# A two-pass attention kernel: two channel quarters of the logits in hi and lo, the scaling shared by POOL and ACT, 22 attn slots, three turn banks

### What does this kernel compute?

```python
# x: (16, 64, 64, 512) fp32; v = groupnorm(x), 32 groups of 16 channels, per image
v = (g - mean(g)) / sqrt(var(g) + 1e-5)
q = einsum('bhwc,dc->bhwd', v, Wq) + bq
attn = einsum('bnc,kc->bnk', q.reshape(b, h * w, c), Mk)      # K = 128
attn = softmax(attn, axis=1)                                  # over the 4096 tokens of an image
attn = attn / (1e-9 + attn.sum(axis=2, keepdims=True))
out = einsum('bnk,ck->bnc', attn, Mv) + bv
out = (out - out.mean((0, 1))) * rsqrt(out.var((0, 1)) + 1e-5) * gamma + beta   # over all images
out = out.reshape(v.shape) + v
result = x + where(out > 0, out, 0.2 * out)
```

### What does the change do?

One more quarter of the logits goes from fp32 to hi and lo (XSPLIT 2), and the lags from the logits on grow by one step. The scaling of the exponentials is done by POOL for tiles 1, 3 and 4 of each batch and by ACT for the five others, with both last batches treated apart. The scaled weights are made in two steps: ACT makes the hi parts and, a step later, the two fp32 quarters; POOL makes the two upper quarters and from them the lo parts. The turned tiles use three PSUM banks after the last transpose instead of two, and attn of the second pass has 22 slots instead of 8, four of them in the stage buffer. The first constant of the second pass is spread in a PSUM area of its own, ahead of the channel side, and POOL scales x of tile 1 before it adds the first constant.

```diff
@@ -18,18 +18,20 @@
 LAG_XSPLIT = 9
-LAG_LOGITS = 10
-LAG_EXP = 11
-LAG_PROBS = 18
-LAG_TURN = 19
-LAG_NORM = 20
-LAG_GRAM = 21
-XSPLIT = 1
+LAG_LOGITS = 11
+LAG_EXP = 12
+LAG_PROBS = 19
+LAG_TURN = 20
+LAG_NORM = 21
+LAG_GRAM = 22
+XSPLIT = 2
 STAGE = 3
 SOFT = 11
 ATTN_SLOTS = 3
 X_SLOTS = 12
-A2_SLOTS = 8
+
+A2_MAIN = 18
+A2_SLOTS = A2_MAIN + 4
 HL_SLOTS = 4
...
@@ -285,8 +289,8 @@
         def turn_bank(n):
-            late = n + LAG_TURN - NS - 2
-            return ps[:, 1, :] if late >= 0 and late % 2 == 0 else turn_b
+            k = n + LAG_TURN - NS - 2
+            return (ps[:, 1, :], ps[:, 2, :], turn_b)[k % 3] if k >= 0 else turn_b
...
@@ -301,9 +305,21 @@
+        def scaled_by_pool(n):
+
+            return n >= NS - SB or (n < NS - 2 * SB and n % SB in (1, 3, 4))
+
         def attn_done(n):
             return (attn_ready, n + 1) if late(n) is None else (attn_ready_act, late(n) + 1)
+
+        def T_p(b):
+
+            return misc[:, CC:2 * CC] if b == 0 else aux_b[:, CC:2 * CC]
+
+        def attn2_slot(n):
+            q = n % A2_SLOTS
+            return attn2[:, q, :] if q < A2_MAIN else stage[:, 2, (q - A2_MAIN) * 4 * K:(q - A2_MAIN + 1) * 4 * K]
...
@@ -338,7 +354,7 @@
                     for i in range(HL_SLOTS):
-                        sp.dma_start(attn2[:, i, :], attn_dram[i]).then_inc(attn2_loaded[i], 16)
+                        sp.dma_start(attn2_slot(i), attn_dram[i]).then_inc(attn2_loaded[i], 16)
                 n = s + STAGE
...
@@ -352,9 +368,13 @@
             sp.dma_start(MvC[:, :, :], Mv.rearrange("(c p) k -> p c k", p=P)).then_inc(mv2_loaded, 16)
-            for i in range(HL_SLOTS, A2_SLOTS):
-                sp.dma_start(attn2[:, i, :], attn_dram[i]).then_inc(attn2_loaded[i], 16)
+            for i in range(HL_SLOTS, A2_MAIN):
+                sp.dma_start(attn2_slot(i), attn_dram[i]).then_inc(attn2_loaded[i], 16)
+
             sp.wait_ge(late_spilled, 16 * LATE_ATTN)
+            sp.wait_ge(gram_done, NS)
+            for i in range(A2_MAIN, A2_SLOTS):
+                sp.dma_start(attn2_slot(i), attn_dram[i]).then_inc(attn2_loaded[i], 16)
...
@@ -413,16 +433,11 @@
-                if b is not None:
-                    pool.wait_ge(weights_scaled, b + 1)
-                    pool.tensor_tensor(A_hl[:, b % 2, 1, :, :], ATs[:, b % 2, CH - XSPLIT:CH, :], A_hl[:, b % 2, 0, :, :],
-                                       ALU.subtract).then_inc(weights_lo, 1)
-
                 n = tile_at(s, LAG_PROBS)
-                if n is not None and not NS - 2 * SB <= n < NS - SB:
+                if n is not None and scaled_by_pool(n):
                     q = n % SOFT
                     pool.wait_ge(fscale_ready, n // SB + 1)
-                    if n == NS - SB:
+                    if n >= 1:
                         pool.wait_ge(probs_ready, n)
...
@@ -434,6 +449,19 @@
                         .then_inc(x_lo_ready, 1)
+
+                b = batch_at(s, 2)
+                if b is not None:
+                    pool.wait_ge(rstd_ready, b + 1)
+                    pool.tensor_tensor(ATs[:, b % 2, CH - XSPLIT:CH, :], AT[:, CH - XSPLIT:CH, :],
+                                       rstd[:, b, CH - XSPLIT:CH].unsqueeze(2).to_broadcast([P, XSPLIT, K]), ALU.mult)\
+                        .then_inc(weights_upper, 1)
+                b = batch_at(s, 3)
+                if b is not None:
+                    pool.wait_ge(weights_hi, b + 1)
+                    pool.wait_ge(weights_upper, b + 1)
+                    pool.tensor_tensor(A_hl[:, b % 2, 1, :, :], ATs[:, b % 2, CH - XSPLIT:CH, :], A_hl[:, b % 2, 0, :, :],
+                                       ALU.subtract).then_inc(weights_lo, 1)
...
@@ -471,8 +499,10 @@
                                ALU.mult).then_inc(MvT2_ready, 1)
+            scale_x(1)
             add_constant(0)
-            for i in range(1, NS):
+            add_constant(1)
+            for i in range(2, NS):
                 scale_x(i)
...
@@ -573,7 +603,7 @@
                         pe.wait_ge(xt_copied, 2 * NS)
-                        pe.wait_ge(*attn_done(n - 2))
+                        pe.wait_ge(*attn_done(n - 3))
                     elif n >= 1:
...
@@ -621,7 +651,7 @@
                     pe.wait_ge(rstd_ready, B)
-                    pe.wait_ge(xt_copied, 2 * NS)
+                    pe.wait_ge(*attn_done(NS - 1))
                 else:
...
@@ -633,10 +663,9 @@
                     pe.wait_ge(bn_self, 8)
-                    pe.wait_ge(Wc_lo_ready, 1)
                 pe.wait_ge(r_bc_ready, b + 1)
                 for c in range(CM):
-                    mm = pe.transpose(aux_b[:, CC + c * P:CC + (c + 1) * P], Tcol[:, b, CM + c:CM + c + 1].to_broadcast([P, P]),
+                    mm = pe.transpose(T_p(b)[:, c * P:(c + 1) * P], Tcol[:, b, CM + c:CM + c + 1].to_broadcast([P, P]),
                                       ident[:, :])
...
@@ -715,8 +744,8 @@
             token_weights()
+            spread_constant(0)
             channel_side(0)
-            spread_constant(0)
...
@@ -772,11 +801,14 @@
                         act.wait_ge(logits_ready, SB * (b - 1))
-                    for c in range(CH):
-                        act.activation(ATs[:, b % 2, c, :], AT[:, c, :], ACT.Identity, scale=rstd[:, b, c:c + 1])
                     for c in range(XSPLIT):
                         ins = act.activation(A_hl[:, b % 2, 0, c, :], AT[:, CH - XSPLIT + c, :], ACT.Identity,
                                              scale=rstd[:, b, CH - XSPLIT + c:CH - XSPLIT + c + 1])
+                    ins.then_inc(weights_hi, 1)
+                b = batch_at(s, 3)
+                if b is not None:
+                    for c in range(CH - XSPLIT):
+                        ins = act.activation(ATs[:, b % 2, c, :], AT[:, c, :], ACT.Identity, scale=rstd[:, b, c:c + 1])
                     ins.then_inc(weights_scaled, 1)
...
@@ -786,10 +818,11 @@
                        .then_inc(fscale_ready, 1)
-                if n is not None and NS - 2 * SB <= n < NS - SB:
+                if n is not None and not scaled_by_pool(n):
                     q = n % SOFT
                     act.wait_ge(fscale_ready, n // SB + 1)
-                    act.wait_ge(probs_ready, n)
+                    if n >= 1:
+                        act.wait_ge(probs_ready, n)
                     act.activation(soft[:, q, :], soft[:, q, :], ACT.Identity, scale=fscale[:, n // SB % 2, n % SB:n % SB + 1])\
...
@@ -955,9 +988,9 @@
                     dve.wait_ge(tsum_e_ready, n + 1)
-                    if late(n) is not None and late(n) >= 2:
-                        dve.wait_ge(attn_ready_act, late(n) - 1)
-                    dve.reciprocal(tinv[:, n % 2, :], tsum_e[:, :]).then_inc(tinv_ready, 1)
+                    if late(n) is not None and late(n) >= 3:
+                        dve.wait_ge(attn_ready_act, late(n) - 2)
+                    dve.reciprocal(tinv[:, n % 3, :], tsum_e[:, :]).then_inc(tinv_ready, 1)
                     dve.wait_ge(tinv_ready, n + 1)
...
@@ -983,6 +1016,12 @@
+                if s == NS - SB + LAG_PROBS:
+                    dve.tensor_tensor(gstd[:, :, :], var_e[:, :, :], rstd[:, :, :], ALU.mult).then_inc(bn_self, 1)
+                    dve.wait_ge(attn_added, NS - LATE_ATTN)
+                    dve.tensor_reduce(acc_sum[:, :], attn_acc[:, :].rearrange("p (t k) -> p k t", t=4), AX.X, ALU.add)\
+                       .then_inc(acc_summed, 1)
+
                 if s < NS:
```

More of the change, by code:

```diff
@@ L106, in gated_attention_kernel @@
         tjunk = sb("tjunk", [P, 1])
-        tinv = sb("tinv", [P, 2, 4])
+        tinv = sb("tinv", [P, 3, 4])
         mcol = sb("mcol", [P, 1])
@@ L130, in gated_attention_kernel @@
             A_hl = sb1("A_hl", [P, 2, 2, XSPLIT, K], F32R)
-        attn2 = sb("attn2", [P, A2_SLOTS, 4 * K])
+        attn2 = sb("attn2", [P, A2_MAIN, 4 * K])
         attnT_hi = sb("attnT_hi", [P, 3, ST], F32R)
@@ L200, in gated_attention_kernel @@
         weights_scaled = sem("weights_scaled")
+        weights_hi = sem("weights_hi")
+        weights_upper = sem("weights_upper")
         weights_lo = sem("weights_lo")
@@ L374, in _ @@
                         sp.wait_ge(attnT_ready, n - A2_SLOTS + 1)
-                        sp.dma_start(attn2[:, q, :], attn_dram[n]).then_inc(attn2_loaded[q], 16)
+                        sp.dma_start(attn2_slot(n), attn_dram[n]).then_inc(attn2_loaded[q], 16)
             for q in range(X_SLOTS):
@@ L647, in turn_attn @@
                 for t in range(4):
-                    mm = pe.transpose(turn2_b[:, t * P:(t + 1) * P], attn2[:, i % A2_SLOTS, t * K:(t + 1) * K], ident[:, :])
+                    mm = pe.transpose(turn2_b[:, t * P:(t + 1) * P], attn2_slot(i)[:, t * K:(t + 1) * K], ident[:, :])
                 mm.then_inc(attnT_ready, 1)
@@ L804, in _ @@
                         ins = act.activation(attn_late[:, late(n), t, 0:K], tb[:, t * K:(t + 1) * K], ACT.Identity,
-                                             scale=tinv[:, n % 2, t:t + 1])
```

(5 more changed lines are left out.)

### What does the profiler show before the change?

The page is one execution under the profiler, slowest core; times in us unless marked ns, Lnnn a source line. Parts: engine busy times, 40 slices in busy tenths (PEclk is TensorE's granted clock), DMA queues, the critical chain, the costliest instruction groups (busy, mean ns, idle before and its releaser), DMA issues.

```text
span 1542.3 us, 26927 instructions
## 1 busy us (share of the span) xinstructions
PE 1476.1 (96%) x9491; PEld 1207.8 (78%) x9491; DVE 1243.3 (81%) x2276; ACT 948.3 (61%) x1611; POOL 1168.6 (76%) x780
## 2 busy tenths in 40 slices
PE   6999999999999999999998999999999999999997
PEld 6677777777777777777667999988888888888886
DVE  6778888888888888888766888888778877788776
ACT  4666665666666666666555666665555555555554
POOL 0257777777777777777765999988888888888886
PEclk9999999999999999999999999999999999999999
DMA  9656666666666656666575999999999999999997
GB/s 355 220 206 220 214 215 215 220 213 212 224 208 226 215 208 226 215 211 217 194 265 167 357 422 422 423 423 422 423 423 424 423 423 423 423 424 423 419 421 294
DMA packets 98276, 473.36 MB, mean 307 GB/s; under 512 B 10320, under 2 KB 16992, under 8 KB 48992
## 3 DMA queue, kind: packets, MB, share of 16 engines
q1 hardware_dynamic: 98144, 471.65, 79.3%
HBM read 303.83 MB, written 167.77 MB: 306 GB/s over the span
## 4 chain that ended last, share of the span: by engine, by line
PE 61%; SPq 18%; DMA 15%; DVE 3%; issue 1%; ACT 1%; POOL 1%; POOLq 0%; DVEq 0%; ACTq 0%
PE ps L555 21%; DMA attn<-attn_spill 15%; PE ps L524 14%; SPq L370 7%; PE ps L562 6%; SPq L365 5%; SPq L375 5%; PE ps L580 4%; PE ps L588 3%; PE ps L670 2%; PE ps L682 2%; PE ps L648 1%; PE ps L659 1%; PE ps L692 1%; PE ps L661 1%
## 5 line engine op out<-in xcount | busy, mean ns | idle before, releaser
L452 POOL TENSOR_TENSOR stage<-ring,r_bc 128x1024 f32<-128x1024 f32 x128 | 303.7, 2372 | 96.0 <-DVE ps L1097 80.8
L990 DVE BATCH_NORM_STATS2 bnst<-ring 128x6 f32<-128x512 f32 x512 | 316.0, 679 | 56.5 <-ACT ring L767 56.5
L555 PE MATMUL ps<-ring,ATs 128*128 128x512 f32 x768 | 354.0, 597 | 0.6 <-ACT soft L754 0.5
L460 POOL TENSOR_TENSOR stage<-stage,T_bc 128x1024 f32<-128x1024 f32 x128 | 307.7, 2404 | 15.2 <-ACT T_bc L839 4.2
L1103 DVE TENSOR_TENSOR ring<-ps,ring 128x1024 f32<-128x1024 f32 x256 | 301.5, 1219 | 3.2 <-ACT ps L860 1.4
L1097 DVE TENSOR_TENSOR ps<-ps,stage 128x512 f32<-128x512 f32 x256 | 177.3, 698 | 132.4 <-PE ps L661 113.3
L767 ACT ACTIVATE ring<-ps 128x1024 f32<-128x1024 f32 x256 | 248.1, 1021 | 54.8 <-PE ps L524 54.0
L524 PE MATMUL ps<-ident,stage 128*128 128x128 f32 x2048 | 246.5, 274 | 10.6 <-DMA stage<-in_x_dram 9.3
L854 ACT ACTIVATE stage<-ps,Tcol,rstd 128x512 f32<-128x512 f32 x256 | 188.3, 780 | 111.0 <-PE ps L694 110.9
L524 PEld LDWEIGHTS ps<-ident,stage 128*128 128x128 f32 x2048 | 228.3, 141 | 12.8 <-issue 5.7
L555 PEld LDWEIGHTS ps<-ring,ATs 128*128 128x128 f32 x768 | 136.0, 190 | 124.0 <-issue 122.4
(11 more groups left out here) (137 smaller groups left out, 2596.9 us busy)
## 6 DMA issues: line engine op xcount, KB each, us to landing
stage<-in_x_dram SPq DMA_DIRECT2D x128, 1024.0 KB, 5.1
ring<-in_x_dram SPq DMA_DIRECT2D x128, 1024.0 KB, 21.4
out_dram<-ring SPq DMA_DIRECT2D x128, 1024.0 KB, 21.4
attn<-attn_spill SPq DMA_DIRECT2D x128, 256.0 KB, 20.5
attn_spill<-attn SPq DMA_DIRECT2D x117, 256.0 KB, 2.2
attn_spill<-stage SPq DMA_DIRECT2D x11, 256.0 KB, 3.5
ring<-in_L_conv_Wq_dram SPq DMA_DIRECT2D x1, 1024.0 KB, 8.2
ring<-in_L_conv_Mk_dram SPq DMA_DIRECT2D x1, 256.0 KB, 5.0
```

What stands on the lines that cost most here:

```text
L452: pool.tensor_tensor(xr[:, i % 2, :, :], xt, r_bc[:, b % 2, :].unsqueeze(1).to_broadcast([P, 4, CC]), ALU.mult).then_inc(xr_scaled, 1)
L460: pool.tensor_tensor(xr[:, i % 2, :, :], xr[:, i % 2, :, :], T_bc[:, b % 2, :].unsqueeze(1).to_broadcast([P, 4, CC]), ALU.add).then_inc(xr ...
L555: pe.matmul(bank, ATs[:, par, c, :], ring[:, n % X_SLOTS, c * ST:(c + 1) * ST], start=(c == 0), stop=False, skip_group_check=True)
L990: ins = dve.bn_stats(bnst[:, s // SB % 2, c, s % SB, :], ring[:, s % X_SLOTS, c * ST:(c + 1) * ST])
```

### How long did it take before?

| | before |
|---|---|
| median time | 1544.4 us |
| profiled execution, its span | 1544.07 us, 1542.3 us |
| PE, DVE, ACT, POOL busy, share of the span | 96%, 81%, 61%, 76% |
| 100 to 400 us (first pass), busy of PE, DVE, ACT, POOL | 300.00, 255.13, 196.80, 228.03 us |
| 800 to 830 us (between the passes), GB/s in each 10 us | 198, 281, 114 |
| 830 to 850 us, GB/s in each 10 us | 38, 233 |
| chain at 829 us: POOL adds the constant, scales x of tile 1, adds the constant | 2.35, 2.37, 2.40 us |
| granted TensorE clock, 100 to 780 us | 1.00 |

### What happened to the run time?

Faster: a run takes 1.5% less time than it did.

The changed kernel took 1521.97 us (median of 4 runs, 1519.03 to 1523.73) against 1544.83 us of the kernel before on the same chip: ratio 0.9848, 95% interval 0.9832 to 0.9864. The forecast was 1517 us, in a range of 1507 to 1530.

What follows compares the result with a forecast made beforehand. The prediction took TensorE to bound the first pass and DMA the second. Its terms, 20.5 + 5 + 8 - 5 - 1.5 = 27 us less, gave 1517 us, range 1507 to 1530.

Steps and rivals of the forecast that it cites:

- 20.5 us, from 0.16 us for each of 128 tiles: First pass, TensorE: moving one more quarter to hi and lo takes 0.16 us off each of 128 tiles, 20.5 us.
- Forecast were 8 us: Second pass, bound by DMA: with 22 attn slots instead of 8, attn reads stop 14 tiles sooner, 8 us less.
- That POOL would fit: First pass: POOL comes to about 5.3 us of a 5.77 us tile, ACT to about 4.7 us; it fits, closely.
- The case on the slow side: First pass: TensorE waits for POOL at every tile, 6.3 us a tile; about 1578 us in all; slower given 0.03.
- 5 us less between the passes: Between the passes: third turn bank loosens turning and scaling, second scaling of x moves ahead of the first constant; 5 us less.
- 0.3 us a batch, 5 us in all: First pass, once a batch: later guess of rstd holds VectorE, low half of weights may hold TensorE; 5 us lost.
- One more step of lag: At the ends: one more step of lag adds some 1.5 us.

### Why was the prediction right, and where it was off?

**The main cause.** The kernel got faster because one more quarter of the logits is made of three fp32r products in place of an fp32 one, in a first pass in which TensorE is never idle. Two fp32 and two split quarters take 1.72 + 1.38 = 3.10 us, where three and one took 3.28 us. The eight tiles of a batch went from 48.75 to 47.41 us. With that quarter put back alone and all else left as changed, a batch took 48.77 us, and the kernel lost more than half of its gain: 0.9934 of the time of before, where the whole change has 0.9848. The forecast was 20.5 us, from 0.16 us for each of 128 tiles; measured were 0.17 us a tile, 21.5 us for 128.

**The second cause.** The second pass is bound by DMA at 423 GB/s, and 22 slots let 14 more tiles of attn be read between the passes, where DMA has room. Forecast were 8 us; the second pass went from 711.7 to 703.1 us. With 8 slots it took 712.1 us, and with 22 slots that were filled only once DMA was busy, 712.3 us. So it is the bytes moved out of the pass that count, not how far ahead attn is read.

**That POOL would fit.** Forecast were 5.3 us of POOL a tile and 4.7 us of ACT; measured were 273.4 / 300 x 5.93 = 5.4 us and 241.8 / 300 x 5.93 = 4.8 us, the 5.93 being a 47.41 us batch over eight tiles. (The forecast began at 4.5 us of POOL before the change; by the same reckoning, 48.75 us over eight tiles, it was 4.6.) The case on the slow side, that TensorE waits for POOL at every tile, did not come. It was near: with all scaling on POOL it was busy 291 us in 300, a batch took 47.75 us instead of 47.41, and the kernel 0.9898 of the time of before.

**The step that failed: 5 us less between the passes.** Nothing was won there; it took 0.9 us more. The drain from the last logits to the last Gram product became 2.8 us shorter, and the third turn bank is 1.4 us of it: with two banks the last turn came 16.36 us after the last logits instead of 14.95, and the whole kernel was as fast. Then the stretch from the Gram product to the second pass became 3.7 us longer. The forecast saw that the second scaling of x would leave its place behind the first constant, and not that in its new place it runs beside VectorE's small steps: the product bn_o of 128x4 elements took 2.30 us and ended with POOL's scaling, where it took 0.15 us in the kernel before. With the old order put back alone it took 0.15 us again, and the stretch 12.6 us instead of 16.2. The Trainium skill, in its page "SBUF — State Buffer", section "SBUF: two separate sides", says that VectorE and GpSimd (POOL) share a pair of SBUF ports and that a VectorE instruction with two SBUF inputs and a GpSimd instruction that reads SBUF lock each other out for a whole instruction; by that rule bn_o, whose inputs both lie in SBUF, waits for POOL's scaling to end, and the trace agrees, with an end at 812.21 us beside 812.20 us.

Some 2.4 of the 3.7 us are this order: with the changed order and a last write of attn that landed as fast as before the change (2.7 us), the stretch was 14.9 to 15.0 us in three other runs. Nor did the move win anything later: the second pass took 703.2 us with the old order and 703.1 with the new. The other 1.2 us are read from the traces only. The last write of attn took 3.94 us to land in the profiled execution, and the first scaling of x, which waits for it, ran ahead of the guess for the batch statistics and held it until 807.3 us, although its input had been ready since 805.6 us. Besides, TensorE, which had waited 3.36 and 1.56 us just before, did its next six products 0.43 us apart instead of 0.23; the granted clock of 810 to 820 us was 0.67 on average, between the levels of 1.2 and 2.4 GHz. With the old order the same products were as slow, so their slowness does not come from the order, although the low clock was shorter there: 0.90 and 0.93 from 800 to 810 and from 810 to 820 us, against 0.99 and 0.67.

**The size was right and the place wrong: 0.3 us a batch, 5 us in all.** It was forecast that the guess of rstd, coming later from POOL, and the low half of the weights would hold up TensorE in every batch. The guess did hold VectorE, 12.7 us in 13 waits from 100 to 700 us; but TensorE did not wait in the steady batches, which became shorter by exactly eight times what a tile won. It waited for the low half in two batches alone, 1.82 us in the first and 2.01 us in the last. In the first it also waited 0.7 us longer for a copy than with one quarter, and its clock fell behind these waits (0.83 from 50 to 60 us), which cost 1.5 us: in three runs with the same first pass and a full clock there, the first batch took 41.0 us instead of 42.5. Together that is 6.1 us, or 4.6 without the clock, where 5 were forecast. That the two agree is luck, since no batch in between paid.

**One more step of lag: 1.5 us forecast, 1.2 us measured.** With the longer lags and one quarter, the last logits came at 797.8 us, where the kernel before had them at 796.6. Here, too, the parts are others than the forecast's. The step itself cost nothing: the stretch from the first batch's product for the shift (its mark) to that of the last batch became 3.5 us shorter, and the one from there to the last logits 2.9 us longer. The rest is 1.8 us ahead of the first mark, where TensorE's clock fell (0.66 from 15 to 20 us in that run, 0.70 in the changed kernel). Whether the change causes this is open: the clock fell there in six traces of changed kernels, and neither in that of the kernel before nor in that of the run with all scaling on POOL, whose first mark stood at 42.0 us as before.

In sum the forecast had 27 us, and 22.9 us were measured, 21.7 between the two traces. Up to the last logits 20.5 - 5 - 1.5 = 14.0 us were forecast and 14.0 measured, partly by luck as told above. The second pass gave 8.6 us instead of 8. What was missing is the term between the passes: 5 us forecast, 0.9 us lost.

### What carries over to other kernels?

Where one engine never idles in the steady stretch, a cheaper form of its costliest work pays at its full size, as long as each helper keeps a few per cent of room: with POOL busy 91% of the steady stretch TensorE lost nothing there, with 97% the kernel gave some 7 us back. Look at the first and the last batch by themselves, as some 5 to 6 us went there. Where a stretch is bound by DMA, deeper buffers help only by the bytes that they let move into an idle stretch ahead of it, so price them as bytes over bandwidth. Steps of a serial chain between two passes are not priced by their own times alone: ask what each other engine runs beside them.

### What was not expected of the hardware?

A VectorE instruction of 0.15 us took 2.30 us beside a POOL instruction of 2.53 us, and both ended together. Before the change the same happened one step earlier: bn_eps took 0.88 us while POOL scaled x, and 0.17 us in the trace of the changed kernel, where POOL was still idle. And the batches of the first pass repeat to 0.01 us over ten batches, so that one trace resolves 0.01 us a batch where the whole runs spread over 4.7 us.
